# A Mamba-2 block on one core: y_diag by channels, output product in split f32r, softplus on GpSimd, branch biases added in PSUM

### Which function is being tuned?

```python
xn = layernorm(x)                                   # 256 wide
z, xBC, dt = split(xn @ W_in, [512, 512 + 768])     # dt: 8 heads
dt = softplus(dt + dt_bias)
xs, B, C = split(silu(causal_conv4(xBC) + conv_b))  # 512, 128, 128
y = ssd(xs * dt, -exp(A_log) * dt, B, C) + xs * D   # chunked scan, state 128 x 512
y = rmsnorm(y * silu(z)) * rms_w
attn = layernorm(xn + y @ W_out) * ln_g + ln_b
ffn = tanh(xn @ W1 @ W2 @ W3 + bias)
out = x + attn + ffn
```

### What does the change do?

The new kernel differs in most stages:

- `y_diag` forms Y transposed, channels on partitions: the 64 columns of `xdt` are the weights, and even and odd heads write the lower and the upper half of the PSUM partitions. VectorE adds the skip term in that layout (`y_skip`), and TensorE turns the sum back (`y_tokens`, four transposes for each q). GpSimd's `add_skip` and ScalarE's copy of the token layout (`xsb`) are gone.
- The output product takes three f32r products for each block, as the projections do; VectorE makes the low part of y (`y_low`).
- The product of ones and biases, which started each branch sum, is gone; VectorE adds the biases to both banks in PSUM (`add_bias`), and ScalarE then reads both at once.
- Softplus moves from VectorE to GpSimd, all but its reciprocal, with 5 terms for 6 before. The first layer norm is applied by ScalarE. GpSimd works the scales of both q at once.
- Ahead of the loop each weight has a semaphore of its own and the loads are in order of need; the first step's norm and transposes run beside them. The order of work of every engine is written anew, and the last stage of a step is one pass earlier.

```diff
             def branch_project(k, b, q):
...
-                mul(bank, ones_r[:, :], bias_r[:, :], start=True, stop=False)
...
+            def add_bias(k):
+                dve.wait_ge(f_in_psum[0], k + 1)
+                dve.wait_ge(f_in_psum[1], k + 1)
...
+                v.tensor_tensor(ring[:, :, 0:FB], ring[:, :, 0:FB], brow[:, :].unsqueeze(1).to_broadcast([P, Q, FB]), ALU.add)\
+                    .then_inc(fb_done, 1)
...
             def y_diag(k, q):
...
-                    last = mul(yd_bank[:, h * HD:(h + 1) * HD], mm[:, q, h], xdt[:, q, h * HD:(h + 1) * HD],
+                    half = slice(h % 2 * HD, (h % 2 + 1) * HD)
+                    last = mul(yd_bank[half, h // 2 * P:(h // 2 + 1) * P], xdt[:, q, h * HD:(h + 1) * HD], mm[:, q, h],
                                start=True, stop=True)
...
+            def y_tokens(k, q):
+                pe.wait_ge(t2_done[q], k + 1)
+                for ki in range(KI):
+                    last = tr(yd_bank[:, ki * P:(ki + 1) * P], yct[:, q, ki * P:(ki + 1) * P], ident[:, :])
                 last.then_inc(yd_in_psum[q], 1)
...
+                pairs = []
                 for ki in range(KI):
-                    last = mul(yoff_bank[:, 0:D], yts[:, q, ki], wo[:, ki], start=ki == 0, stop=ki == KI - 1)
+                    pairs += [(yts[:, q, ki], woh[:, ki]), (yts[:, q, ki], wol[:, ki]), (ytl[:, q, ki], woh[:, ki])]
+                last = split_products(yoff_bank[:, 0:D], pairs)
...
+            def y_skip(k, q):
...
+                v.tensor_tensor(yct[:, q], yd_bank[:, :], xd[:, q], ALU.add).then_inc(t2_done[q], 1)
...
-                v.tensor_tensor(yd_bank[:, :], yd_bank[:, :], t2[:, q], ALU.add).then_inc(y_done[q], 1)
+                v.tensor_tensor(yd_bank[:, :], yd_bank[:, :], t1[:, q], ALU.add).then_inc(y_done[q], 1)
...
+            def y_low(k, q):
...
+                v.tensor_tensor(ytl[:, q], bank, yts[:, q].bitcast(F32), ALU.subtract).then_inc(ytl_done[q], 1)
...
-            def add_skip(k, q):
-                pool.wait_ge(t1_done[q], k + 1)
-                pool.wait_ge(xd_done[q], k + 1)
-                g.tensor_tensor(t2[:, q], t1[:, q], xd[:, q], ALU.add).then_inc(t2_done[q], 1)
...
+            def softplus(k, b, i):
...
+                if i == 0:
+                    ins = g.tensor_tensor(sv[:, :], ee[:, :], rc[:, :], ALU.mult)
+                elif i == 1:
+                    ins = g.tensor_tensor(ww[:, :], sv[:, :], sv[:, :], ALU.mult)
...
-            for dst, src in loads:
-                sp.dma_start(dst, src).then_inc(s_load, 16)
```

More of the change, by code:

```diff
@@ L221, in begun, with at_start @@
             return not isinstance(step, int) or step >= 0
+        def at_start(step):
+            return isinstance(step, int) and step == 0
         def apart(eng):
@@ L379, in _ @@
             pool.sem_inc(s_const, 1)
[L380 to L381 removed]
+            ahead = []
             def layer_norm_scale(k):
+                if at_start(k) and ahead:
+                    return
                 pool.wait_ge(mv1_done, k + 1)
@@ new lines, in output @@
+            def output(k, b):
+                pool.wait_ge(hn_done[0], k + 1)
+                pool.wait_ge(hn_done[1], k + 1)
+                pool.wait_ge(stored[b], count16(k, b))
+                both = [P, Q, D]
+                g.tensor_tensor(obuf[:, b], hh[:, :, :], lng[:, :].unsqueeze(1).to_broadcast(both), ALU.mult).then_inc(hg_done, 1)
+                pool.wait_ge(hg_done, k + 1)
+                g.tensor_tensor(obuf[:, b], obuf[:, b], res[:, b], ALU.add).then_inc(out_done, 1)
+            layer_norm_scale(0)
@@ L495, in one_pass @@
+            ahead.append(0)
             def one_pass(k, b):
-                b1, bo = (b + 1) % BUF, (b - 1) % BUF
+                b1, b2, bo = (b + 1) % BUF, (b + 2) % BUF, (b - 1) % BUF
+                if live(k + 1):
+                    softplus(k + 1, b1, 9)
+                    softplus(k + 1, b1, 10)
                 if live(k - 1):
-                    scale_x(k - 1, 1)
+                    rms_scale(k - 1)
                 if live(k + 1):
-                    halo(k + 1, b1)
-                if live(k - 1):
-                    add_skip(k - 1, 1)
-                    decay_state(k - 1, bo, 1)
+                    softplus(k + 1, b1, 11)
@@ L526, in one_pass @@
                 if live(k - 1):
-                    rms_scale(k - 1, 1)
-                if live(k):
-                    skip_x(k, 1)
-                    add_skip(k, 0)
+                    last_norm_scale(k - 1)
+                if live(k + 1):
+                    scale_x(k + 1, b1, 0)
                 if live(k - 1):
-                    last_norm_scale(k - 1, 1)
-                    output(k - 1, bo, 1)
-                if live(k):
-                    mask_g(k, 1)
+                    output(k - 1, bo)
@@ new lines, in one_pass @@
+                if live(k + 1):
+                    mask_g(k + 1, 0)
+                    decay_state(k + 1, b1, 0)
+                    skip_x(k + 1, b1, 1)
+                if live(k + 2):
+                    softplus(k + 2, b2, 0)
+                    softplus(k + 2, b2, 1)
+                    softplus(k + 2, b2, 2)
+                    softplus(k + 2, b2, 3)
+                    softplus(k + 2, b2, 4)
+                    softplus(k + 2, b2, 5)
+                    softplus(k + 2, b2, 6)
+                    softplus(k + 2, b2, 7)
+                    softplus(k + 2, b2, 8)
@@ L568, in _ @@
-            v.tensor_tensor(own[:, :], own[:, :], owner[:, :], ALU.add)
-            v.tensor_tensor(inner[:, :], inner[:, :], member[:, :], ALU.add)
-            dve.wait_ge(s_high, 4)
-            for src, at, n, scale in parts:
-                for kd in range(KD):
-                    v.scalar_tensor_tensor(out=wl[:, kd, at:at + n], in0=src[:, kd], scalar=scale,
-                                           in1=wh[:, kd, at:at + n].bitcast(F32), op0=ALU.mult, op1=ALU.subtract)
-            v.tensor_tensor(bias_r[LO:LO + 1, :], brow[LO:LO + 1, :], bias_r[LO:LO + 1, :].bitcast(F32), ALU.subtract)
@@ L577, in _ @@
-            for ki in range(KI):
-                v.tensor_scalar(wo[:, ki], wo[:, ki], rmsw[:, ki:ki + 1], None, ALU.mult)
-            for m, bank in enumerate((ring0, ring1)):
-                dve.wait_ge(s_fhigh, m + 1)
-                last = v.tensor_tensor(wl[:, m, FC:FC + D], bank[:, 0:D], wh[:, m, FC:FC + D].bitcast(F32), ALU.subtract)
-            last.then_inc(s_split, 1)
-            dve.wait_ge(s_split, 2)
+            ahead = []
             def norm_stats(k, b):
+                if at_start(k) and ahead:
+                    return
@@ L601, in norm_mean_var @@
                 last.then_inc(mv1_done, 1)
-            def norm_apply(k, b):
-                if begun(k - BUF):
-                    dve.wait_ge(h_done[1], k - BUF + 1)
-                dve.wait_ge(rs1_done, k + 1)
-                for q in range(Q):
-                    last = v.tensor_scalar(xn[:, b, q], xin[:, b, q], mv1[:, q, 0:1], rs1[:, q:q + 1],
-                                           ALU.subtract, ALU.mult)
-                last.then_inc(xn_done, 1)
             def low_part(k, b):
+                if at_start(k) and ahead:
+                    return
                 dve.wait_ge(xh_done, k + 1)
@@ new lines, in out_weights @@
+            def out_weights():
+                dve.wait_ge(l_wo, 16)
+                for ki in range(KI):
+                    last = v.tensor_scalar(woh[:, ki], wo[:, ki], rmsw[:, ki:ki + 1], None, ALU.mult)
+                last.then_inc(s_woh, 1)
+                dve.wait_ge(s_woh, 1)
+                for ki in range(KI):
+                    last = v.scalar_tensor_tensor(out=wol[:, ki], in0=wo[:, ki], scalar=rmsw[:, ki:ki + 1],
+                                                  in1=woh[:, ki].bitcast(F32), op0=ALU.mult, op1=ALU.subtract)
+                last.then_inc(r_out, 1)
@@ L700, in last_h @@
+            def y_low(k, q):
+                if at_start(k) and q == 0:
+                    out_weights()
+                dve.wait_ge(yts_done[q], k + 1)
+                bank = yd_bank[:, :].rearrange("p (k t) -> p k t", k=KI)
+                v.tensor_tensor(ytl[:, q], bank, yts[:, q].bitcast(F32), ALU.subtract).then_inc(ytl_done[q], 1)
             def last_h(k, b, q):
                 if begun(k - 1):
-                    dve.wait_ge(hg_done[q], k)
+                    dve.wait_ge(hg_done, k)
@@ L716, in last_mean_var @@
                 if begun(k - 1):
-                    dve.wait_ge(shift2_done[q], k)
+                    dve.wait_ge(shift2_done, k)
                 apart(dve)
                 v.bn_aggr(mv2[:, q], st2[:, q]).then_inc(mv2_done[q], 1)
+            norm_stats(0, 0)
+            norm_mean_var(0)
+            dve.wait_ge(s_an, 1)
+            v.tensor_scalar(a_neg[:, :], a_neg[:, :], -1.0, None, ALU.mult)
+            dve.wait_ge(s_const, 1)
```

(245 more changed lines are left out.)

584 lines of the change are left out of this document (225 added, 359 removed).

### What did one profiled run look like?

One profiled execution on the slowest core, in us unless ns is written; L12 is line 12 of the kernel. 1 busy time (PEld: TensorE's weight loads), 2 busy tenths in 40 slices (PEclk: granted clock), 3 DMA queues, 4 the chain that ended last, 5 costly groups with the idle time before them and its releaser, 6 DMA issues.

```text
span 855.5 us, 18389 instructions
## 1 busy us (share of the span) xinstructions
PE 800.8 (94%) x4944; PEld 671.5 (78%) x4944; DVE 726.5 (85%) x1826; ACT 681.3 (80%) x1767; POOL 702.0 (82%) x1096
## 2 busy tenths in 40 slices
PE   1479999999999999999999999999999999999974
PEld 1368888888888888888888888888888888888753
DVE  1669899998999999899999999999999998998741
ACT  1169888898888888988888889888888898888841
POOL 4036888898888889988888899888888988888884
PEclk9689999999999999999999999999999999999986
DMA  5000000000000000000000000000000000000000
GB/s 174 0 1 13 14 26 26 26 11 14 25 25 25 25 25 25 6 19 25 25 25 25 25 25 1 24 25 25 25 25 25 25 0 24 25 25 13 14 13 25
DMA packets 20848, 19.98 MB, mean 23 GB/s; under 512 B 2646, under 2 KB 20568, under 8 KB 20824
## 3 DMA queue, kind: packets, MB, share of 16 engines
q1 hardware_dynamic: 20824, 19.71, 7.2%
HBM read 11.31 MB, written 8.39 MB: 23 GB/s over the span
## 4 chain that ended last, share of the span: by engine, by line
POOL 39%; DVE 25%; issue 17%; PE 13%; ACT 2%; SPq 2%; POOLq 1%; DVEq 1%; DMA 0%; ACTq 0%
DVE u L624 7%; POOL xw L446 7%; PE ring L1012 5%; POOL obuf L491 4%; POOL left L434 3%; POOL sdec L453 3%; POOL xd L461 3%; POOL rs L483 3%; DVE pa L646 3%; POOL right L430 3%; DVE lay L677 3%; POOL obuf L493 3%; POOL btg L441 2%; DVE lay L683 2%; PE yoff_bank L1149 2%
## 5 line engine op out<-in xcount | busy, mean ns | idle before, releaser
L624 DVE SCALAR_TENSOR_TENSOR u<-ring,cw,u 128x256 f32<-128x256 f32 x576 | 260.5, 469 | 30.4 <-ACT u L847 29.8
L1012 PE MATMUL ring<-xhl,wh 128*128 128x262 f32 x768 | 174.8, 319 | 3.4 <-DVE u L624 3.4
L1012 PE MATMUL ring<-wh,xhl 128*128 128x512 f32 (+1 forms) x512 | 164.1, 374 | 3.3 <-DVE u L624 3.3
L1012 PEld LDWEIGHTS ring<-xhl,wh 128*128 128x128 f32 x768 | 124.7, 193 | 43.6 <-DVE u L624 21.6
L847 ACT ACTIVATE u<-ring,cb,cw 128x256 f32<-128x256 f32 x192 | 107.9, 562 | 45.6 <-PE ring L1012 40.9
L907 ACT ACTIVATE xdt<-xsb,dts 128x64 f32<-128x64 f32 x512 | 128.5, 335 | 0.0
L1131 PE MATMUL yd_bank<-xdt,lay 128*128 128x64 f32 x1024 | 123.2, 274 | 0.9 <-ACT yts L916 0.9
L1149 PE MATMUL yoff_bank<-wo,yts 128*128 128x256 f32 x512 | 122.1, 382 | 1.1 <-ACT yts L916 0.7
L1131 PEld LDWEIGHTS yd_bank<-xdt,lay 128*128 128x128 f32 x1024 | 121.2, 194 | 1.7 <-ACT yts L916 1.3
L1012 PE MATMUL ring<-xhl,wl 128*128 128x262 f32 x384 | 110.2, 287 | 0.0
L1012 PEld LDWEIGHTS ring<-wh,xhl 128*128 128x128 f32 x512 | 93.9, 192 | 20.0 <-issue 7.2
(11 more groups left out here) (134 smaller groups left out, 1995.7 us busy)
## 6 DMA issues: line engine op xcount, KB each, us to landing
xin<-in_x_dram SPq DMA_DIRECT2D x32, 256.0 KB, 2.9
out_dram<-obuf SPq DMA_DIRECT2D x32, 256.0 KB, 2.8
lay<-in_w_in_dram SPq DMA_DIRECT2D x1, 1288.0 KB
wo<-in_w_out_dram SPq DMA_DIRECT2D x1, 512.0 KB
lay<-in_f1t_dram SPq DMA_DIRECT2D x1, 256.0 KB
lay<-in_f2t_dram SPq DMA_DIRECT2D x1, 256.0 KB
lay<-in_f_dram SPq DMA_DIRECT2D x1, 256.0 KB
lng<-in_ln_g_dram SPq DMA_DIRECT2D x1, 128.0 KB
```

The costliest lines, as they stand in the source:

```text
L624: v.scalar_tensor_tensor(out=u[:, ct], in0=conv_bank(ct)[:, :, t:t + P], scalar=cw[:, ct, t:t + 1], in1=u[:, ct], op0=ALU.mult, op1=ALU.ad ...
L1012: last = mul(out, a, c, start=first and i == 0, stop=i == n - 1)
```

### How fast was the old version?

| what | value |
|---|---|
| time, median of 3 runs (lowest to highest) | 857.06 us (856.53 to 857.24) |
| profiled execution: time, span | 857.2 us, 855.5 us |
| busy: TensorE, its weight loads | 800.8 us (94%), 671.5 us (78%) |
| busy: VectorE, ScalarE, GpSimd | 726.5 (85%), 681.3 (80%), 702.0 us (82%) |
| one step in the middle of the loop | 24.5 us |
| chain that ended last, by engine | GpSimd 39%, VectorE 25%, issue 17%, TensorE 13% |

### What happened to the run time?

Change in run time: -7.1%.

The new kernel takes 797.05 us (median of 4 runs, 796.18 to 797.78); the kernel before took 857.15 us beside it. The ratio is 0.9293, with a 95% interval of 0.9272 to 0.9314: 60 us less.

What follows compares the result with a forecast made beforehand. TensorE's own work was taken to set the 24.5 us step, VectorE close behind. A step of about 23.3 us gives 32 x -1.2 = -38 us, with -20 us outside the loop about 800 us, range 778 to 840.

Steps and rivals of the forecast that it cites:

- Two heads side by side: In `y_diag`, 64-column weights on two array halves halve the loads and may let two heads overlap, saving up to 1.9 us.
- The terms of the sum: TensorE's changes in a loop step: output product, bias products, `y_tokens` transposes and `y_diag`, together -1.5 or +0.4 us.
- the two `y_diag`: On TensorE in the old loop, 32 passes a step taking 2 x 1.9 = 3.8 us, seemingly bound by 128-column weight loads.
- the new transposes: On TensorE in the loop, the `y_tokens` transposes add up to 2 x 0.6 = 1.2 us a step.
- The saving on `y_diag`: On TensorE in the loop, up to 1.9 us a step if two heads run side by side.
- the output product: On TensorE in the loop, from 2 x 1.73 = 3.5 us a step to 24 x 0.12 = 2.9 us.
- the biases: On TensorE in the loop, two bias products go, 0.24 us a step.
- the sum of -1.5 us a step: TensorE's change in a loop step if two heads overlap, +0.4 us if not; -1.2 us was used for the forecast.
- The other engines: In the loop VectorE ends about 1 us a step lighter; GpSimd loses 2 x 1.3 us, gains about 3; none takes over.
- Ahead of and behind the loop: Starting loads and weight splits by need, and ending one pass earlier, should save some 20 us.
- The way to lose: In the loop, no head overlap and the `yd` bank chain idling TensorE over 1 us a step: about 880 us.

### Why the prediction held

The forecast was 800 us (778 to 840), faster; measured were 797.05 us.

**The main cause.** TensorE set the step before and has less to do in a step now. It was busy for 299.9 of 300 us in the loop, and leaving out 2 us of VectorE's work a step in the old kernel moved its time by only 7 us (851.07 beside 858.13). In the new kernel TensorE's products are about 1.4 us shorter in a step by their starts in the trace, and the step went from 24.48 to 23.05 us. This is 40.6 of the 60 us. By far the largest item is `y_diag`: 16 passes took 1.71 us, with 128 columns of weights for a stream of 64, and take 1.03 us now, with 64 columns of weights on alternating halves of the output partitions, because the two halves run side by side. A run of its own shows 21 us of this; the rest of the 40.6 us is put down to TensorE by the starts in the traces alone.

**Two heads side by side.** The prediction took it that weight loads of 128 columns bound `y_diag`, that loads of 64 columns would halve them, and that two heads may run side by side on different halves; it staked the size of the gain on this. That the heads run side by side is shown: with only the order of the heads changed, so that neighbours write the same half, the 16 passes took 1.51 us and the kernel 818.17 us. So at least 21 us of the 60 hang on the alternation. In the new kernel the passes start in twos, within 0.01 us of each other, and pairs follow by 0.11 us. In the other order four passes start one by one, eight overlap and four start one by one, so that order does not take the whole overlap away. The shorter loads alone did not make a pass shorter: a load's record fell from 192 to 136 ns, but a pass follows the one before it on its half by 0.11 us, as the passes of the kernel before did. The Trainium skill says in TensorE: Matmul & The Clock Gate, Part 3: Packing small matmuls, that products whose outputs start at different column groups of the partitions run at the same time. The trace agrees by its pairs; the 16 passes do not halve from 1.71 us, since 0.15 us of the 1.03 lie outside the 8 x 0.11 us.

**The terms of the sum.** The prediction put the two `y_diag` at 3.8 us and the new transposes at up to 1.2 us, from the durations of the records. These hold the latency at the end; from start to start they are 3.4 and 0.9 us. The saving on `y_diag` was put at up to 1.9 us and is 1.4, and the transposes cost 0.3 us less than put; the output product (0.6 us less) and the biases (0.3 us less) came about as put. Two errors nearly cancelled, so that the sum of -1.5 us a step came close to the 1.4 us of the trace: in this the forecast was lucky. It then kept 1.2 of it and 1.43 came.

**The other engines.** The prediction had VectorE end 1 us a step lighter, and none of the others take over. VectorE went from 22.4 to 22.0 us a step, so the relief was less than half of that, and with the shorter step it is busy for 286 of 300 us. GpSimd was put at some 0.4 us heavier and is 1.4 us lighter, 20.2 us a step for 21.7. VectorE does bound the new kernel in part: 0.75 us more of its work in a step cost 0.28 us, and 0.96 us more of TensorE's cost 0.67. That fits the choices that trade one engine for the other, which move little here. With the biases added by a product with ones again (TensorE +0.3 us, VectorE -0.7 us a step) the kernel took 794.31 us, and with the float32 output product again (TensorE +0.6, VectorE -1.4) 800.13 us; by their intervals neither is told apart from 797.05.

**Ahead of and behind the loop.** Predicted were some 20 us; 15.5 + 3.7 = 19 us were measured by the first and the last product of the state. The time was in waiting for all loads and in the splits on VectorE ahead of the first norm: the first transposes start at 13.2 us, where they started at 32.5. This was read from the two traces and not tried by a run of its own, nor was the share of the granted clock, which rose from 0.59 to 0.79 between 24 and 40 us.

**The way to lose.** The prediction named a slower end, if the two heads did not overlap and the longer chain TensorE, VectorE, TensorE, VectorE on the one bank of `y_diag` left TensorE idle for over 1 us a step. It did not come: the heads do overlap, and TensorE's records fill 300.00 of 300 us, which leaves room for short stands only. That a late result can cost as much is shown by another one. With softplus on VectorE again, its last result came 2.2 us late for TensorE in each step, and the kernel took 905.15 us. That GpSimd takes softplus matters at least for when the result is there; that VectorE had no time for it is not shown.

### What carries over to other kernels?

Cost a product on TensorE from start to start, not by the length of its record, and count the start of what follows with it. A product that loads 128 columns to stream 64 can be turned round; here the turn did not make a pass shorter, but the turned product fills half of the output partitions, and alternating the halves let two run side by side. When one engine is full and the next is at 95%, a change that trades work between them is worth less than either term: measure both with a run that adds work to one alone. Put a short dependent chain where its last result is early, whichever engine works it.

### What did the runs show of the hardware?

- Float32 passes that write different halves of the output partitions ran side by side: sixteen passes, in twos within 0.01 us and 0.11 us from pair to pair, took 1.03 us. With the heads of one half ahead of those of the other, four passes started one by one, eight overlapped and four started one by one, and the sixteen took 1.51 us.
- A float32 pass with weights of 128 columns took 0.11 us whether it streamed 64 columns (`y_diag` of the kernel before) or 16 (the two rows below, 0.22 us for two passes). Turned round, with weights of 64 columns and a stream of 128, it took 0.11 us again, as a transpose does with 128 of each.

```profile
515.41 0.38 PE L1070 MATMUL bg_bank<-a_wide,after 128*128 128x16 f32 x2
515.63 0.47 PE L1071 MATMUL bg_bank<-upto,a_wide 128*128 128x128 f32 x2
```

- A float32 product of 256 columns cost two passes of 0.216 us, three f32r products 3 x 0.12 us: the split into three f32r products is the cheaper one.
- VectorE's instructions `pa<-pa,ww` on 128 x 16 elements took 686 ns on the mean from 300 to 600 us, but the mean mixes 12 records of 0.17 us with 24 of 0.92 to 0.99 us. All 24 long ones begin while GpSimd works on 128 x 512 elements and end within 0.04 us after it. Other instructions with two inputs as small took 0.16 us where GpSimd did no such work. Two GpSimd rows of the kernel before, then VectorE's:

```profile
507.38 1.27 POOL L410 TENSOR_TENSOR res<-res,lnb 128x512 f32<-128x512 f32 x1
...
510.52 1.27 POOL L467 TENSOR_TENSOR lay<-lay,xd 128x512 f32<-128x512 f32 x1
```
```profile
507.73 0.96 DVE L646 SCALAR_TENSOR_TENSOR pa<-pa,ww 128x16 f32<-128x16 f32 x1
...
510.90 0.93 DVE L646 SCALAR_TENSOR_TENSOR pa<-pa,ww 128x16 f32<-128x16 f32 x1
...
512.85 0.16 DVE L650 SCALAR_TENSOR_TENSOR pb<-pa,sv 128x16 f32<-128x16 f32 x1
```

So it looks as if much of the 2 us a step that these records take was time in which VectorE stood for GpSimd. The Trainium skill, GPSIMD Engine Reference, 1. Specifications, lists among the engine's properties that its SBUF interfaces are shared with VectorE and contended by VectorE's instructions with two SBUF inputs; this case agrees, but no run here took GpSimd away.
